# Four-block transformer step on one core: scan steps placed in the exchange waits and late slots, normalisations by pairs of token tiles

**Trace summary.** How to read it: one execution, slowest core, us unless ns; L and a number is a source line. 1 busy time by engine, 2 the same in 40 slices (tenths; PEclk the granted TensorE clock), 3 DMA queues, 4 the chain that set the end, 5 groups by cost and what they waited for, 6 DMA issues and landing times.

```text
span 5719.1 us, 64459 instructions
## 1 busy us (share of the span) xinstructions
PE 4162.3 (73%) x18704; PEld 2077.6 (36%) x18704; DVE 3653.0 (64%) x6504; ACT 2191.1 (38%) x3141; POOL 1484.1 (26%) x1275
## 2 busy tenths in 40 slices
PE   1568777787777778777687777877777777777877
PEld 0333324343342433424343243433424334243443
DVE  4476666657667575675766666576775756756645
ACT  2234344243442434433343342434424344333424
POOL 5241231313223141230413213132230412304100
PEclk7689889898888988888898898988978888888988
DMA  2110211102111111211202111011211012111011
GB/s 89 48 51 14 56 49 47 52 11 56 45 53 49 42 37 32 55 47 42 58 11 56 49 47 52 16 51 45 54 47 41 29 40 55 47 42 56 8 38 38
DMA packets 134092, 250.73 MB, mean 44 GB/s; under 512 B 16112, under 2 KB 87600, under 8 KB 121152
## 3 DMA queue, kind: packets, MB, share of 16 engines
q1 hardware_dynamic: 133696, 245.97, 15.7%
HBM read 185.09 MB, written 59.24 MB: 43 GB/s over the span
## 4 chain that ended last, share of the span: by engine, by line
PE 41%; DVE 24%; issue 14%; DMA 7%; ACT 6%; POOL 4%; SPq 3%; DVEq 1%; ACTq 0%; POOLq 0%
PE ps_u L536 8%; DVE mx L1162 7%; PE ps_u L760 6%; PE ps_u L519 4%; DMA qkT<-scratch 3%; PE ps_u L648 3%; DVE state L1061 3%; PE ps_u L626 3%; PE ps_o L519 3%; PE ps_o L667 2%; DMA qkT<-m_rows 2%; PE ps_u L512 2%; ACT wide L890 2%; PE ps_u L727 2%; DMA scratch<-wide 2%
## 5 line engine op out<-in xcount | busy, mean ns | idle before, releaser
L1162 DVE TENSOR_REDUCE mx<-ps_u 128x2 f32<-128x1024 f32 (+3 forms) x1024 | 1008.0, 1017 | 387.2 <-PE ps_u L626 219.9
L890 ACT ACTIVATE wide<-ps_u 128x1024 f32<-128x1024 f32 (+3 forms) x1024 | 850.0, 863 | 566.0 <-PE ps_u L648 304.9
L1443 POOL TENSOR_TENSOR cs<-state,c_row 128x512 f32<-128x512 f32 x480 | 627.2, 1307 | 1617.4 <-DVE state L1061 1575.2
L626 PE MATMUL ps_u<-qkT 96*128 96x512 bf16 (+3 forms) x2048 | 714.6, 432 | 352.1 <-DMA qkT<-scratch 275.2
L648 PE MATMUL ps_u<-qkT 99*128 99x512 bf16 (+3 forms) x2048 | 603.9, 374 | 162.6 <-DMA qkT<-m_rows 103.9
L1447 POOL TENSOR_TENSOR acc<-acc,cs 128x512 f32<-128x512 f32 x480 | 634.8, 1322 | 70.2 <-POOL cs L1443 64.4
L816 ACT ACTIVATE decay<-ssm_xn,a_neg 128x512 f32<-128x512 f32 x512 | 346.3, 716 | 455.4 <-DVE state L1061 455.3
L626 PEld LDWEIGHTS ps_u<-qkT 96*128 96x128 bf16 x2048 | 210.6, 114 | 741.1 <-issue 336.8
L667 PE MATMUL ps_o<-wide,v_strip 128*32 128x512 f32 (+3 forms) x4096 | 467.2, 529 | 11.0 <-ACT wide L890 10.7
L760 PE MATMUL ps_u<-w_exp,fT 128*128 128x512 f32 x832 | 404.8, 634 | 0.0
L648 PEld LDWEIGHTS ps_u<-qkT 99*128 99x128 bf16 x2048 | 195.0, 104 | 530.3 <-issue 202.6
(11 more groups left out here) (203 smaller groups left out, 6424.5 us busy)
## 6 DMA issues: line engine op xcount, KB each, us to landing
qkT<-scratch SPq DMA_DIRECT2D x384, 256.0 KB, 5.0
c_row<-c_rows SPq DMA_DIRECT2D x256, 256.0 KB, 3.3
scratch<-wide SPq DMA_DIRECT2D x128, 384.0 KB, 4.9
x_tok<-in_x SPq DMA_DIRECT2D x16, 512.0 KB, 3.5
out<-base SPq DMA_DIRECT2D x16, 512.0 KB, 3.3
qkT<-m_rows SPq DMA_DIRECT2D x384, 4.0 KB
w_exp<-in_w_exp SPq DMA_DIRECT2D x1, 2048.0 KB
w_fc<-in_w_fc SPq DMA_DIRECT2D x1, 1024.0 KB
```

The costliest lines, as they stand in the source:

```text
L626: mm = pe.matmul(bank[:, j, 0:n], qT[0:KQK, h, qt * P:(qt + 1) * P], kT[0:KQK, h, 0:n], start=True, stop=bool(l))
L890: act.activation(prob[i % 2][:, u, :, 0:n], bank[:, :, 0:n], ACT.Exp, scale=QK_SCALE).then_inc(g.evac["main", "act"], 1)
L1162: dve.tensor_reduce(mx[:, qt, h:h + 2], bank[:, :, 0:n], AX.X, ALU.max).then_inc(g.evac["main", "dve"], 1)
L1443: pool.tensor_tensor(dst, state[half][:], c_row[n % 2][:], ALU.mult).then_inc(state_used, 1)
```

**Starting point.**

| what | value |
|---|---|
| time before, median of 3 runs | 5720.45 us (5709.89 to 5722.6) |
| the profiled execution, its own time | 5720.88 us |
| span of its trace | 5719.1 us |
| busy: TensorE, weight load, VectorE, ScalarE, GpSimd | 73%, 36%, 64%, 38%, 26% |
| chain that ended last: TensorE, VectorE, issue, DMA, ScalarE, GpSimd | 41%, 24%, 14%, 7%, 6%, 4% |
| mean granted clock of TensorE | 0.857 |

**Task.**

```python
x = _layernorm(x + ssm_and_gelu(x))        # 16 scan steps (NS = 16) over 512 tokens
x = _layernorm(x + attn_and_moe(x))        # 16 heads, 8 experts, top 2
x = _layernorm(x + attn_lora(x))           # 16 heads
x = _layernorm(x + sine_mlp(x))

# the scan of the first block
dA = exp(delta[..., None] * A)
dBx = (delta * x)[..., None] * Bm[:, :, None, :]
hs = scan(h[t] = dA[t] * h[t-1] + dBx[t])
y = einsum('bldn,bln->bld', hs, Cm) + x * Dp

# the layer norm
mu = mean(x); var = mean((x - mu) ** 2)
(x - mu) * rsqrt(var + 1e-05)
```

**Modification.** Of the 16 scan steps, step 0 and steps 11 and 12 are issued behind the products of the v rows, that is, in the wait for the exchange, the two steps that stood around the norm before the second attention (`SCAN_IN1`) are gone from there, and the second attention has three steps in its slots instead of four. `ssm_dt` and the addition of the output bias go to the same place (`beside` in the second attention). In the first attention seven steps stay in the slots, at later ones (up to slot 13). `scan_out` moves by two slots, or one on TensorE and ScalarE, `front_sum` and `front_norm` by one slot to earlier ones. In the experts' loop the row product is issued behind the first of four products of a tile, the scan behind the sixth expert instead of the seventh. The norms behind the first attention, the experts and the second attention are done in two pairs of token tiles, with GpSimd's root for each pair. `transpose_tok` takes each token tile as soon as it is there, and the first products of q, k, `fc` and `up` wait for the copy of one half of the features at a time. The order of the loads of `c_row` follows; those hunks, the ones for `feature_out`, the MLPs, `gelu_in` and the semaphore counts are left out below.

```diff
@@ -48,12 +48,14 @@
 TWO_PI = 6.283185
 TWO_PI_HI, TWO_PI_LO = 6.28125, 0.0019353071795864769
 ROUND = 12582912.0
-N_DVE_STEP, N_DVE_SSM, N_DVE_MLP = 110, 17, 19
+N_DVE_STEP, N_DVE_SSM, N_DVE_MLP = 107, 17, 19
 LN_PER_SEQ = 5
 LN_MLP, LN_IN0, LN_MOE, LN_IN1, LN_UP = range(LN_PER_SEQ)
 
-SCAN_A0, SCAN_MOE, SCAN_IN1, SCAN_A1 = (0, 1, 2, 3, 4, 5, 6), (7, 8, 9), (10, 11), (12, 13, 14, 15)
-SLOT_OF = {0: 0, 1: 2, 2: 4, 3: 6, 4: 8, 5: 10, 6: 12, 12: 0, 13: 3, 14: 6, 15: 9}
+NVAR, VAR_AT = 8, (0, 1, 2, 4, 6)
+
+SCAN_X0, SCAN_A0, SCAN_MOE, SCAN_X1, SCAN_A1 = (0,), (1, 2, 3, 4, 5, 6, 7), (8, 9, 10), (11, 12), (13, 14, 15)
+SLOT_OF = {1: 0, 2: 2, 3: 5, 4: 7, 5: 9, 6: 11, 7: 13, 13: 1, 14: 4, 15: 7}
 
 
 (V_LN1, V_LN2, V_BDT, V_DP, V_G1, V_B1, V_G2, V_B2, V_BQ, V_BK) = range(10)
...
@@ -504,18 +506,20 @@
         def _(pe):
             def transpose_tok(seq, src, name, ready):
 
-                for half in range(KD):
-                    bank = g.wait_free(pe, seq, f"{name}{half}")
-                    if half == 0:
-                        ready()
-                    for t in range(T):
-                        mm = pe.transpose(bank[:, t * P:(t + 1) * P], src[:, t, half * P:(half + 1) * P], ident[:])
-                    mm.then_inc(g.filled["main"], 1)
-
-            def feature_out(seq, name, w, src, m):
+                banks = [g.wait_free(pe, seq, f"{name}{half}") for half in range(KD)]
+                for t in range(T):
+                    ready(t)
+                    for half in range(KD):
+                        mm = pe.transpose(banks[half][:, t * P:(t + 1) * P], src[:, t, half * P:(half + 1) * P], ident[:])
+                        if t == T - 1:
+                            mm.then_inc(g.filled["main"], 1)
+
+            def feature_out(seq, name, w, src, m, ready=None):
 
                 bank = g.wait_free(pe, seq, f"{name}{m}")
                 for k in range(KD):
+                    if ready and m == 0:
+                        ready(k)
                     mm = pe.matmul(bank[:], w[:, k, m * P:(m + 1) * P], src[:, k, :], start=(k == 0), stop=(k == KD - 1))
                 mm.then_inc(g.filled["main"], 1)
 
...
@@ -698,8 +701,8 @@
                         for n in SCAN_A1 if l else SCAN_A0:
                             if i == SLOT_OF[n]:
                                 ssm_row(ssm, n)
-                        if l and i in (NSLOT - 3, NSLOT - 2):
-                            scan_out(ssm, i - (NSLOT - 3))
+                        if l and i in (NSLOT - 4, NSLOT - 3):
+                            scan_out(ssm, i - (NSLOT - 4))
 
             def main(seq, prev, ssm):
 
@@ -716,20 +719,20 @@
                         more[m]()
                 for l, w in enumerate((w0, w1)):
                     src = x1 if l else xn
-                    if l and ssm is not None:
-                        ssm_row(ssm, SCAN_IN1[0])
-                    transpose_tok(seq, src, f"in{l}_", lambda: pe.wait_ge(tok_ready, seq * 4 * T + (3 if l else 1) * T))
-                    g.wait_evac(pe, seq, f"in{l}_{KD - 1}")
+                    transpose_tok(seq, src, f"in{l}_", lambda t: pe.wait_ge(tok_ready, seq * 4 * T + (2 if l else 0) * T + t + 1))
                     for half in range(KD):
                         bank = g.wait_free(pe, seq, f"qk{l}_{half}")
-                        for n, name in enumerate("qk"):
-                            for k in range(KD):
+                        for k in range(KD):
+                            if half == 0:
+                                g.wait_evac(pe, seq, f"in{l}_{k}")
+                            for n, name in enumerate("qk"):
                                 mm = pe.matmul(bank[:, n, :], w[name][:, k, half * P:(half + 1) * P], fT[:, k, :],
                                                start=(k == 0), stop=(k == KD - 1))
                         mm.then_inc(g.filled["main"], 1)
-                        if l and half == 0 and ssm is not None:
-                            ssm_row(ssm, SCAN_IN1[1])
                     token_out(seq, f"v{l}_", w["v"], fT)
+                    if ssm is not None:
+                        for n in SCAN_X1 if l else SCAN_X0:
+                            ssm_row(ssm, n)
                     attention(seq, l, ssm)
                     bank = g.wait_free(pe, seq, f"wo{l}")
                     g.wait_evac(pe, seq, f"a{l}_0")
...
@@ -753,7 +756,7 @@
                         mm.then_inc(g.filled["main"], 1)
                         for t in range(T):
                             for e2 in range(E // 2):
-                                if ssm is not None and t < len(SCAN_MOE) and e2 == 0:
+                                if ssm is not None and t < len(SCAN_MOE) and e2 == 1:
                                     ssm_row(ssm, SCAN_MOE[t])
                                 bank = g.wait_free(pe, seq, f"moe{t * E // 2 + e2}")
                                 for k in range(KD):
...
@@ -848,9 +851,6 @@
                 if l == 0 and ssm is not None:
                     softplus_tail(ssm, 1)
                     ssm_step_done.end()
-                if l and ssm is not None:
-                    ssm_decay(ssm, SCAN_IN1[1])
-
                 for half in range(KD):
                     bank = g.wait_filled(act, seq, f"qk{l}_{half}")
                     wait_past(act, qk_stored, (seq * 2 + l) * 4 * 16)
@@ -868,6 +868,9 @@
                     bank = g.wait_filled(act, seq, f"v{l}_{t}")
                     act.activation(v_heads(t), bank[:, 0:D].rearrange("p (h d) -> p h d", d=HD),
                                    ACT.Copy).then_inc(g.evac["main", "act"], 1)
+                if ssm is not None:
+                    for n in SCAN_X1 if l else SCAN_X0:
+                        ssm_decay(ssm, n)
 
                 def maxima_out(gr):
 
@@ -893,8 +896,8 @@
                         for n in SCAN_A1 if l else SCAN_A0:
                             if i == SLOT_OF[n] + 1:
                                 ssm_decay(ssm, n)
-                        if l and i in (NSLOT - 2, NSLOT - 1):
-                            scan_out(ssm, i - (NSLOT - 2))
+                        if l and i in (NSLOT - 3, NSLOT - 2):
+                            scan_out(ssm, i - (NSLOT - 3))
                     if i and i % T == 0:
 
                         gr = i // T - 1
...
@@ -1080,14 +1082,43 @@
             def ln_apply(seq, k, src, dst, done):
 
                 step.wait()
-                dve.wait_ge(var_ready, seq * LN_PER_SEQ + k + 1)
-                dve.wait_ge(rstd_ready, seq * LN_PER_SEQ + k + 1)
+                dve.wait_ge(var_ready, seq * NVAR + VAR_AT[k] + 1)
+                dve.wait_ge(rstd_ready, seq * NVAR + VAR_AT[k] + 1)
                 for t in range(T):
                     done(dve.tensor_scalar(dst[:, t, :], src[:, t, :], mv[:, k, t, 0:1], rs[:, k, t:t + 1], ALU.subtract, ALU.mult))
 
-            def normalise(seq, k, src, dst):
-                ln_stats(seq, k, lambda t: src[:, t, :])
-                ln_apply(seq, k, src, dst, tok)
+            def pair_stats(seq, k, pair, src):
+                for t in (2 * pair, 2 * pair + 1):
+                    step(dve.bn_stats(stat[:, t, :], src[:, t, :]))
+                step.wait()
+                alone(dve)
+                step(dve.bn_aggr(mv[:, k, 2 * pair, :], stat[:, 2 * pair, :]))
+                dve.bn_aggr(mv[:, k, 2 * pair + 1, :], stat[:, 2 * pair + 1, :]).then_inc(var_ready, 1)
+
+            def pair_apply(seq, k, pair, src, dst):
+                step.wait()
+                dve.wait_ge(var_ready, seq * NVAR + VAR_AT[k] + pair + 1)
+                dve.wait_ge(rstd_ready, seq * NVAR + VAR_AT[k] + pair + 1)
+                for t in (2 * pair, 2 * pair + 1):
+                    tok(dve.tensor_scalar(dst[:, t, :], src[:, t, :], mv[:, k, t, 0:1], rs[:, k, t:t + 1], ALU.subtract, ALU.mult))
+
+            def add_and_normalise(seq, name, k, own, res, dst, free=None):
+
+                bank = g.wait_filled(dve, seq, name)
+                for pair in range(2):
+                    ins = dve.tensor_tensor(own[:, 2 * pair:2 * pair + 2, :], bank[:, pair, :].rearrange("p (t d) -> p t d", d=D),
+                                            res[:, 2 * pair:2 * pair + 2, :], ALU.add)
+                    if pair:
+                        ins.then_inc(g.evac["sum", "dve"], 1)
+                        g.wait_evac(dve, seq, name)
+                    else:
+                        step(ins)
+                        step.wait()
+                    pair_stats(seq, k, pair, own)
+                if free is not None:
+                    free()
+                for pair in range(2):
+                    pair_apply(seq, k, pair, own, dst)
 
             def scan_out(seq):
 
@@ -1184,22 +1215,29 @@
                     dve.tensor_tensor(own, bank[:, :, :, 0:HD], recip[:].unsqueeze(3).to_broadcast([P, T, GH, HD]),
                                       ALU.mult).then_inc(g.evac["main", "dve"], 1)
 
+                if ssm is not None:
```

(111 more changed lines are left out.)

**Effect.** New time over old: 0.9697, so faster.

The changed kernel took 5545.18 us (median of 4 runs, 5537.78 to 5552.59) against 5720.24 us before: a ratio of 0.9697, with a 95% interval of 0.9679 to 0.9715.

The account below looks back on a forecast made before the run. It took VectorE to bound the attention slots and chains between engines the norms' surroundings. Terms summed to 18 us a sequence; two thirds, 12 us, over 15 sequences gave 180 us, 5720 to 5540 us, range 5465 to 5625.

Parts of the forecast that it names:

- The early front norm: End of the second attention: issued one slot earlier, the norm's 6.3 us chain should overlap the last values; 4 us a sequence.
- VectorE's first q remainder: Before the second attention: without the two scan steps around the norm, VectorE need not come late to it; 4 us less.
- The second attention's slots: Exchange waits take a little work out of the second attention's busy slots; 1 us a sequence.
- The norms: Pairs, tile-wise transposes, waits by half: about 2 us before second attention's q, 1 us before experts, perhaps 1 us elsewhere.
- The row product's new place: Among the experts: 1 us a sequence, as VectorE is nearly as loaded there as TensorE.
- The first attention: Exchange waits take one scan step and the dt products out of its busy slots; 4 us, TensorE being nearly as busy.
- The later slot: Danger: slot 13's step delays the first attention's end; with late first maxima, 5 us a sequence beyond all gains, 5795 us.
- The cut to two thirds: Whole sequence: of the 18 us summed, 12 us taken, for what other waits give back.

**Why the prediction was right in its sum and wrong in three steps.**

The time forecast was 5540 us (range 5465 to 5625), and 5545.18 us were measured. That the two lie 5 us apart is luck in part: the two terms that were furthest off erred in opposite directions. The main cause of the gain is TensorE's freedom from waits for the scan among the experts, where the row product of a scan step (a small product that needs VectorE's state of the step before) stood in TensorE's queue ahead of a tile's products. It waited 2.9 us twice a sequence for that state; with the product one place later and the scan one expert earlier it waits 0.4 us. With these two edits alone undone, the kernel took 5653.44 us, ratio to before 0.9898 instead of 0.9697, which is 115 of 175 us. The scan's sum and the norm of the scanned block one or two slots earlier are worth 71 us by the same measure, the shorter norms 55 us, and the two steps moved from the norm into the exchange wait 32 us. These are 273 us, more than the gain. The first attention became longer, which takes from it, and the parts need not be independent: the time at half the clock shifted with each of them.

Point by point, per sequence (16 sequences, 15 of them with a scan beside them):

- The early front norm, which closes the second attention, was to give 4 us. It gave 3.6 us; undone, 3.7 us came back.
- VectorE's first q remainder, freed of the scan steps ahead of it, was to give 4 us. From the first q product to the first maximum it gave 4.5 us, of which 3.9 us are shown by the kernel with the two steps put back.
- The second attention's slots, relieved a little, were to give 1 us. The row maxima there took 1.1 us more, so this small step failed. The prediction had seen that VectorE was busy 54.5 of 60 us, but not that the second step of the moved pair would be scanned in front of the fifth maximum, so that four scan steps stand among the maxima instead of three. Against the kernel with the two steps put back, and in the mean of 13 sequences, the first score exponential starts 2.3 us later (17.8 against 15.5 us behind the first maximum), and slots 6 and 10 are later by the same 2.3 us (40.8 against 38.5, 52.9 against 50.6).
- The norms were to give 2 us in front of the second attention, 1 us in front of the experts and 1 us elsewhere. They gave 2.6 us and 1.6 us; the other transposes show no gain.
- The row product's new place was to give 1 us, "as VectorE is nearly as loaded there as TensorE". The stretch became 4.5 us shorter, and 6.6 us longer again in the undone kernel (which had 4.2 us more at half the clock there). This step failed. The two engines are busy 7.3 and 7.5 us a tile, but a tile took 10.2 us, as they waited for each other in turn: TensorE for the state, then VectorE for the bank. With the wait gone a tile takes 7.6 us. A loop of two engines was judged by busy times, where the idle time in front of one instruction had the answer.
- The first attention was to give 4 us, for a scan step and the dt products moved out of its slots. The stretches from its first q product to its output product took 3.9 us more (1.1 - 0.5 + 3.3; the first of these belongs to the norms' edits and not to the slots, as its stretch took 21.7 us instead of 22.7 us with those undone). This is the other large step that failed, and its sign was wrong. No scan step left the slots: step 0 moved out in front and step 7 came in behind, so seven are left, up to slot 13. Without the dt products VectorE was busy 3.6 us less in the row maxima (41.4 instead of 45.0 us), but the stretch became only 0.5 us shorter: VectorE's load was not what set it alone. The later slot was named as a danger in the prediction, and the end of the attention did become longer.
- The cut to two thirds for what other waits give back was a guess of 6 us on a sum of 18 us. The stretches gained 10.8 us in all. From 18 us to there lead 3.5 us more at the experts, 7.9 us less in the first attention, 2.1 us less in the second attention's maxima, 1.0 us less in the MLPs, and 0.3 us for the rest. So 12 us come close because the errors partly cancel, and the cut covers what they leave.

Where the first attention lost its time is read from the traces, and is partly open. In the stretch from the last maximum to the output product, a sequence before with no time at half the clock took 22.35 us; sequences of the changed kernel took 24.25 us with 3.4 us at half the clock and 27.01 us with 9.8 us. Windows of the changed kernel (stretch, length, busy us of TensorE, weight load, VectorE, ScalarE, GpSimd, granted clock, DMA share, GB/s):

```profile
3680.24:3704.49 24.25, 19.03 (x151) 10.01 (x143) 15.00 (x22) 13.20 (x23) 18.11 (x14) 0.93 0.13 41
3005.94:3032.95 27.01, 21.71 (x151) 10.78 (x143) 15.12 (x22) 12.85 (x23) 17.27 (x14) 0.82 0.12 41
```

and of the kernel before:

```profile
4124.18:4146.53 22.35, 17.09 (x150) 9.47 (x142) 14.55 (x20) 12.20 (x22) 17.78 (x14) 1.00 0.16 48
1348.71:1370.97 22.26, 18.55 (x150) 10.04 (x142) 14.25 (x20) 12.28 (x22) 17.66 (x13) 0.92 0.16 48
```

The same instructions in the same order differ by 2.8 us with the clock in the changed kernel. So about 0.4 us is lost for each us at half the clock (2.76 us over 6.4 us). A line through this stretch of all 65 sequences of the five kernels with the new slots (the changed one and the four with a part undone) gives 23.4 us and 0.36 us for each us at half the clock; the kernel before takes 22.2 to 22.4 us without any. By an estimate from these, of the 3.3 us that the stretch grew the 6.2 us more at half the clock are 2.2 us, and the order of work is 1.1 us. No sequence of the new slots had less than 3.4 us at half the clock, so the 1.1 us are extrapolated. The new slots and the low clock come together: the stretch had 6.2 to 8.9 us at half the clock in all five kernels with them, and 1.8 us in the kernel before. A candidate for the order of work is seen in the timeline: in ScalarE's queue the exponentials of step 6 now come at slot 12, ahead of the copy of the third group's values, and TensorE's transposes wait 0.55 us for that copy:

```profile
2341.79 1.33 ACT L819 ACTIVATE decay<-ssm_xn,a_neg 128x512 f32<-128x512 f32 x2
...
2343.01 0.60 ACT L905 ACTIVATE pv<-ps_o 128x512 f32<-128x512 f32 x1
...
2343.66 1.12 PE L610 MATMUL ps_u<-ident,pv 128*128 128x128 f32 x4 [0.55 <-ACT pv L905]
```

With the old slots, the decays stand in odd slots and the copies in even ones. Whether the old slots would bring time back, and whether the clock would then be granted again in that stretch, is argued only; it was not tried. What lowered the clock there is open too: ScalarE's exponentials waited for TensorE's scores in the late slots of one sequence (2.49 us at slot 14), but no run separates waits and clock.

**What to carry to other kernels.**

When a small instruction waits for another engine at the head of an in-order queue, everything behind it waits as well: read the idle time in front of that instruction, not the busy shares of the two engines, and move it behind work that is ready. A wait for a transfer takes on exactly the work that fits in it; what runs over it, such as the second scan here, comes back in the stretch behind at its own length if that stretch is bound by the same engine (2.3 us of scans, 2.4 us of time). Undo each part alone and compare stretch by stretch, for a sum that comes out right can hold two wrong terms. And count what is left in a stretch, not what is moved: one scan step left the first attention's slots and another came in.

**What the runs showed that was not expected.**

Time at half the TensorE clock costs half of itself where TensorE is the bound. In the changed kernel the stretch of both MLPs took 82.1, 83.8 or 85.4 us in the sequences shown, with the same instructions (stretch, length, busy us of TensorE, weight load, VectorE, ScalarE, GpSimd, granted clock, DMA share, GB/s):

```profile
1171.44:1253.55 82.11, 68.83 (x233) 43.14 (x233) 43.99 (x98) 29.53 (x44) 6.99 (x10) 0.96 0.03 8
1506.97:1590.77 83.80, 70.51 (x233) 43.25 (x233) 43.99 (x98) 29.53 (x44) 7.00 (x10) 0.94 0.03 8
2848.18:2933.63 85.45, 72.16 (x233) 44.08 (x233) 44.00 (x98) 29.53 (x44) 6.98 (x10) 0.92 0.02 8
```

These had 6.8, 10.2 and 13.7 us at 1.2 instead of 2.4 GHz, so 6.9 us more cost 3.3 us; the busy time of TensorE's products grew by as much, and that of VectorE, ScalarE and GpSimd did not. The Trainium skill, page "TensorE: Matmul & The Clock Gate", section "Terms", puts the penalty at the time spent at the lower clock times one half; the trace agrees here, and in the first attention's late slots, where TensorE is not the bound all the time, the slope was 0.36 to 0.4.

The inverse root on GpSimd took 0.71 us for two token tiles against 1.03 us for the four of the front norm (128x2 against 128x4 numbers; the 32 of four tiles in the first row took 1.65 us in the mean), so splitting a norm in two shortens this link of the chain too. The line's instructions in the changed kernel (duration ns min/median/max; the first row mixes both forms, 96 of them 128x2):

```profile
L1463 POOL TENSOR_TENSOR rs<-ve,neghalf x128: 706/716/1710, 219.9 to 5505.2; 128x2 f32<-128x2 f32 x96, 128x4 f32<-128x4 f32 x32
...
L1463 POOL TENSOR_TENSOR front_rs<-front_ve,neghalf x16: 1028/1031/1037, 181.1 to 5194.8; 128x4 f32<-128x4 f32 x16
```
